# Attention block of a fused kernel: weighing moved two groups behind, ten exponential buffers, another order inside a group, rows normalised on ScalarE

## What was changed

- The weighing of group g - 2 (before: g - 1) stands in group g, and `probs` has ten buffers instead of eight.
- Inside a group PE's order was score, maximum, score, weighing, score, maximum, score, jobs. It is now two scores, maximum, weighing, two scores, maximum, jobs. The quad's output follows one group later.
- The rows of batches 1 to 3 are normalised on ACT (`Identity` with a scale and a bias), as four separate jobs in four consecutive groups, into the buffer that held the raw context. DVE did them as one job of four instructions. Batch 1's rows are made ahead of the first group.
- `xT`, `q` and `oT` of a batch begin up to a group later or earlier.

```diff
-            timed += [(max(g - 3.5, 0), ("xn", t)), (g + (0.5 if b else 2.5), ("xT", t))]
-            timed += [(g + x, ("q", t, n // 2, n % 2)) for n, x in enumerate((3, 4, 6, 7) if b else (4, 5, 6, 7))] + ...
+            timed += [(g - 6 + n, ("xn", t, n)) for n in range(QT)] * (b > 0) + [(g + 1.5, ("xT", t))]
+            timed += [(g + x, ("q", t, n // 2, n % 2)) for n, x in enumerate((4, 5, 6, 7))] + ...
...
-            timed += [(g + 2.2, ("oT", b - 1))] + ...
+            timed += [(g + 3.2, ("oT", b - 1))] + ...
...
-        steps = [("score", 4 * g)] + [("job", j) for j in tops[:1]] + [("score", 4 * g + 1)] + [("weigh", g - 1)] * (g > 0)
-        steps += [("score", 4 * g + 2)] + [("job", j) for j in tops[1:2]] + [("score", 4 * g + 3)]
-        return steps + [("job", j) for j in tops[2:] + rest]
+        steps = [("score", 4 * g), ("score", 4 * g + 1)] + [("job", j) for j in tops[:1]] + [("weigh", g - 2)] * (g > 1)
+        steps += [("score", 4 * g + 2), ("score", 4 * g + 3)]
+        return steps + [("job", j) for j in tops[1:] + rest]
...
-    NP = 8
+    NP = 10
...
+            if kind == "xn":                       # on ScalarE
+                b, t = j[1:]
+                if t == 0:
+                    act.wait_ge(*by_splitter(("c", b, 1)))
+                    act.wait_ge(shift_set, 1)
+                n = QT * b + t
+                nc.scalar.activation(rows[:, t, :], xt[:, n, :], ACT.Identity, scale=rstd[:, n:n + 1], bias=shift[:, n:n + 1]).then_inc(act_done, 1)
+                return
...
             if kind == "xn":                       # on VectorE
-                b = j[1]
-                if b > 0:
-                    dve.wait_ge(*by_pe(("xT", b - 1)))
                 for t in range(QT):
-                    last = nc.vector.tensor_scalar(xn[:, t, :], xt[:, QT * b + t, :], mv[:, QT * b + t, 0:1],
-                                                   rstd[:, QT * b + t:QT * b + t + 1], ALU.subtract, ALU.mult)
+                    last = nc.vector.tensor_scalar(attn[:, t, :], xt[:, t, :], mv[:, t, 0:1], rstd[:, t:t + 1], ALU.subtract, ALU.mult)
```

More of the change, by code:

```diff
@@ L54, in attention_order @@
     before += [("rate", 1), ("c", 1, 0), ("k", 1, 0, 0), ("k", 1, 0, 1), ("rope", 1, 0), ("c", 1, 1)] + maxes(0)
-    before += [*maxes(1)[:2], ("k", 1, 1, 0), *maxes(1)[2:AHEAD], ("k", 1, 1, 1), ("rope", 1, 1)]
+    before += [*maxes(1)[:2], ("k", 1, 1, 0), *maxes(1)[2:AHEAD], ("k", 1, 1, 1), ("rope", 1, 1)] + [("xn", 1, t) for t in range(QT)]
     timed = []
@@ L60, in attention_order @@
         if t < B:
-            timed += [(max(g - 3.5, 0), ("xn", t)), (g + (0.5 if b else 2.5), ("xT", t))]
-            timed += [(g + x, ("q", t, n // 2, n % 2)) for n, x in enumerate((3, 4, 6, 7) if b else (4, 5, 6, 7))] + [(g + 7.5, ("rope", t, 2))]
+            timed += [(g - 6 + n, ("xn", t, n)) for n in range(QT)] * (b > 0) + [(g + 1.5, ("xT", t))]
+            timed += [(g + x, ("q", t, n // 2, n % 2)) for n, x in enumerate((4, 5, 6, 7))] + [(g + 7.5, ("rope", t, 2))]
             timed += [(g + 13.2 + n, ("v", t, n // 4, n // 2 % 2, n % 2)) for n in range(8)]
@@ L67, in attention_order @@
         if b > 0:
-            timed += [(g + 2.2, ("oT", b - 1))] + [(g + x, ("oP", b - 1, n // 2, n % 2)) for n, x in enumerate((8, 10, 11, 12))]
+            timed += [(g + 3.2, ("oT", b - 1))] + [(g + x, ("oP", b - 1, n // 2, n % 2)) for n, x in enumerate((8, 10, 11, 12))]
     for quad in range(QUADS - 1):
-        timed.append((8 * quad + 9.1, ("out", quad)))
+        timed.append((8 * quad + (10.1 if quad < QUADS - 2 else 9.1), ("out", quad)))
     timed += [(GROUPS - 12.8, ("oT0", B - 1)), (GROUPS - 9.5, ("oP0", B - 1))]
@@ L83, in steps_of @@
         if g >= late:
-            return [("job", ("pair", g)), ("score", 4 * g + 2), ("score", 4 * g + 3), ("weigh", g - 1)] + [("job", j) for j in rest]
-        steps = [("score", 4 * g)] + [("job", j) for j in tops[:1]] + [("score", 4 * g + 1)] + [("weigh", g - 1)] * (g > 0)
-        steps += [("score", 4 * g + 2)] + [("job", j) for j in tops[1:2]] + [("score", 4 * g + 3)]
-        return steps + [("job", j) for j in tops[2:] + rest]
+            steps = [("weigh", g - 2)] * (g == late) + [("job", ("pair", g))]
+            return steps + [("score", 4 * g + 2), ("score", 4 * g + 3), ("weigh", g - 1)] + [("job", j) for j in rest]
+        steps = [("score", 4 * g), ("score", 4 * g + 1)] + [("job", j) for j in tops[:1]] + [("weigh", g - 2)] * (g > 1)
+        steps += [("score", 4 * g + 2), ("score", 4 * g + 3)]
+        return steps + [("job", j) for j in tops[1:] + rest]
     steps = [steps_of(g) for g in range(GROUPS)]
@@ L95, in attention_order @@
     for b in range(1, B):
-        assert index[("xT", b - 1)] < index[("xn", b)] and index[final(order, "q", b - 1)] < index[("xT", b)]
+        assert index[("xT", b - 1)] < index[("xn", b, 0)] and (b == 1 or index[("c", b, 1)] < index[("xn", b, 0)]) and index[final(order, "q", b - 1)] < index[("xT", b)]
         assert all(index[final(order, "v", b - 1, g)] < index[("c", b, g)] for g in range(2))
@@ L127, in cross_attention @@
     rstd = sb("rstd", [P, NT])
+    shift = sb("shift", [P, NT])
     xT_hi = sb("xT_hi", [P, KC, SQ], F32R)
@@ L150, in cross_attention @@
     rec = sb("rec", [P, 16])
-    attn, xn = sb("attn", [P, QT, D]), sb("xn", [P, QT, D])
+    attn = sb("attn", [P, QT, D])
+    rows = craw[:, :, :].rearrange("p k t -> p (k t)").rearrange("p (t d) -> p t d", t=QT)
     aT_hi = sb("aT_hi", [P, KC, SQ], F32R)
     aT_lo = sb("aT_lo", [P, KC, SQ], F32R)
-    mask_i, mask_s = attn[0:B * KT, 0, 0:P].bitcast(I32), attn[0:B * KT, 1, 0:P]
+    mask_i, mask_s = probs[0:B * KT, 8, 0:P].bitcast(I32), probs[0:B * KT, 8, P:2 * P]
     q_dram = nc.dram_tensor("q_pieces", [B, 3, 2, P, SQ], F32, kind="Internal").ap()
@@ L171, in cross_attention @@
     values_prepared, filled = sem("values_prepared"), sem("filled")
-    var_set, std_set = sem("var_set"), sem("std_set")
+    var_set, std_set, shift_set = sem("var_set"), sem("std_set"), sem("shift_set")
     dve_step, pool_step = sem("dve_step"), sem("pool_step")
@@ L185, in on_act @@
     def on_act(j):
-        return j[0] in ("w", "xT", "v", "mxt", "oT", "oT0", "oT1", "root0") or (j[0] in ("q", "k") and not turned_by_dve(j))
+        return j[0] in ("w", "xT", "v", "mxt", "oT", "oT0", "oT1", "root0") or j[0] == "xn" and j[1] > 0 or (j[0] in ("q", "k") and not turned_by_dve(j))
     def lo_by_pool(j):
@@ L191, in on_dve @@
     def on_dve(j):
-        return j[0] in ("xn", "xT", "max", "nm", "out", "oT", "oT0", "oT1", "oP", "oP1", "moments", "tile0", "again0", "rates0") or j in (("c", 0, 0), ("c", 0, 1)) or j in BY_DVE or (j[0] in ("q", "k") and turned_by_dve(j)) or (j[0] == "w" and not lo_by_pool(j))
+        return j[0] in ("xT", "max", "nm", "out", "oT", "oT0", "oT1", "oP", "oP1", "moments", "tile0", "again0", "rates0") or j in (("xn", 0),) or j in (("c", 0, 0), ("c", 0, 1)) or j in BY_DVE or (j[0] in ("q", "k") and turned_by_dve(j)) or (j[0] == "w" and not lo_by_pool(j))
     def on_pool(j):
@@ L320, in load_context @@
                 sp.wait_ge(*by_splitter(("c", *c_blocks[n - 1])))
+            if b > 1 and g == 0:
+                sp.wait_ge(*by_pe(("xT", b - 1)))
             sp.dma_start(craw[:, :, :], io["ctxT"][:, SK * b + 512 * g:SK * b + 512 * g + 512].rearrange("(k p) t -> p k t", p=P)).then_inc(c_in, 16)
@@ L512, in _ @@
             pool.wait_ge(*sets_stored([j for j in in_sets if set_of(*j[1:]) == i][-1]))
+        pool.wait_ge(*by_pe(("xT", B - 1)))
         pieces = []
@@ L627, in _ @@
         act.wait_ge(ones_in, 12 * 16)
+        for b in range(B):
+            act.wait_ge(shut_out[b], 16)
         act.wait_ge(*sets_stored(("rope", 0, 2)))
@@ L675, in statistics @@
             settle()
+            if i > 0:
+                nc.vector.scalar_tensor_tensor(out=shift[:, tiles], in0=mv[:, tiles, 0], scalar=-1.0, in1=rstd[:, tiles], op0=ALU.mult, op1=ALU.mult).then_inc(shift_set, 1)
         def masks():
@@ L886, in job @@
             if kind == "xT":
-                pe.wait_ge(*by_dve(("xn", j[1])))
+                pe.wait_ge(*(by_act(("xn", j[1], QT - 1)) if j[1] > 0 else by_dve(("xn", 0))))
+                xn = rows if j[1] > 0 else attn
                 for k in range(KC):
```

## What the kernel has to compute

```python
x = x + xattn(layernorm(x), ctx, ctx, mask)    # B=4, 512 queries, 1024 keys, D=256, 16 heads of 16
x = x + ffn(layernorm(x))                      # second block: small attention, router, 8 experts, top 2

def xattn(q, k, v, mask):
    query, key_ = rope(heads(q @ w_q.T)), rope(heads(k @ w_k.T))
    value = heads(v @ w_v.T)
    scores = where(mask == 0, -10000, query @ key_.T / sqrt(16))
    return merge(softmax(scores) @ value) @ w_o.T
```

## The kernel as it stood

| what | value |
|---|---|
| time, median of 3 runs | 805.15 us (803.58 to 807.09) |
| the profiled execution | 810.03 us, span 808.2 us |
| PE busy | 706.5 us (87%) |
| DVE busy | 567.1 us (70%) |
| ACT busy | 489.3 us (61%) |
| POOL busy | 356.2 us (44%) |

### Its profile

One profiled execution on the slowest core, in us unless ns is written; L12 is line 12 of the kernel. 1 busy time (PEld: TensorE's weight loads), 2 busy tenths in 40 slices (PEclk: granted clock), 3 DMA queues, 4 the chain that ended last, 5 costly groups with the idle time before them and its releaser, 6 DMA issues. The chain is left out here.

```text
span 808.2 us, 13501 instructions
## 1 busy us (share of the span) xinstructions
PE 706.5 (87%) x4402; PEld 432.6 (54%) x4402; DVE 567.1 (70%) x930; ACT 489.3 (61%) x968; POOL 356.2 (44%) x262
## 2 busy tenths in 40 slices
PE   3256699998999998999999999879976689999996
PEld 3152334444444443444433433557765579999996
DVE  4958878778688778887898893367974315555553
ACT  2010358786677776777877778576644036766773
POOL 4965515129413249156939930000056323444434
PEclk9775679999799998999999999999988599999999
DMA  9576247765857564237867830089357145633221
GB/s 263 186 230 169 96 150 224 226 161 164 267 162 245 149 210 143 79 128 243 267 249 269 278 139 2 2 302 419 75 104 286 49 110 135 124 40 41 32 33 20
DMA packets 59719, 130.73 MB, mean 162 GB/s; under 512 B 8868, under 2 KB 26308, under 8 KB 58196
## 3 DMA queue, kind: packets, MB, share of 16 engines
q1 hardware_dynamic: 33364, 72.86, 28.0%
q0 software_dynamic: 16848, 35.95, 17.3%
q10 hardware_dynamic: 9440, 21.06, 8.9%
HBM read 80.80 MB, written 69.39 MB: 186 GB/s over the span
## 5 line engine op out<-in xcount | busy, mean ns | idle before, releaser
L749 DVE TENSOR_REDUCE mx<-wide 128x2 f32<-128x1024 f32 x256 | 307.5, 1223 | 77.2 <-PE wide L903 75.8
L609 ACT ACTIVATE probs<-narrow 128x512 f32<-128x512 f32 x492 | 265.9, 599 | 87.7 <-PE narrow L942 86.3
L903 PE MATMUL wide<-kst,qst 49*128 49x512 f32 x512 | 181.6, 482 | 22.2 <-DVE mx L749 11.8
L942 PE MATMUL narrow<-qst,kst 51*128 51x512 f32 x492 | 190.3, 462 | 1.8 <-ACT probs L609 1.5
L942 PEld LDWEIGHTS narrow<-qst,kst 51*128 51x128 f32 x492 | 81.3, 191 | 136.1 <-issue 60.8
L957 PE MATMUL values<-probs,vaug 128*17 128x512 f32 x1024 | 139.7, 618 | 1.4 <-ACT probs L609 0.8
L1707 POOL DMA_INDIRECT out<-res,token x39 | 61.2, 1569 | 91.1 <-DMA out<-res,token 64.1
L903 PEld LDWEIGHTS wide<-kst,qst 49*128 49x128 f32 x512 | 74.2, 199 | 37.0 <-DVE mx L749 22.7
L454 POOL TENSOR_TENSOR turn_b<-turn_a,tab 128x1024 f32<-128x1024 f32 x10 | 24.0, 2404 | 71.8 <-ACT turn_a L603 71.3
L1239 POOL DMA_DIRECT2D out<-xt x4 | 5.5, 1377 | 113.6 <-DVE xt L1434 113.6
L1732 ACT ACTIVATE h_hi<-narrow 128x512 fp32r<-128x512 f32 x39 | 23.3, 599 | 41.4 <-PE narrow L1812 39.2
(11 more groups left out here) (287 smaller groups left out, 1369.0 us busy)
## 6 DMA issues: line engine op xcount, KB each, us to landing
list_rows<-in_w ACTq DMA_DIRECT2D x56, 342.0 KB, 4.7
kst<-k_pieces SPq DMA_DIRECT2D x14, 784.0 KB
k_pieces<-turn_a SPq DMA_DIRECT2D x16, 512.0 KB, 4.6
w_hi<-w_hi SPq DMA_DIRECT2D x16, 512.0 KB
w_lo<-w_lo SPq DMA_DIRECT2D x16, 512.0 KB
turn_a<-in_w POOLq DMA_DIRECT2D x11, 512.0 KB, 5.6
w_hi<-turn_b POOLq DMA_DIRECT2D x11, 512.0 KB, 3.0
w_lo<-turn_a POOLq DMA_DIRECT2D x11, 512.0 KB, 4.7
```

Of the source, the lines that this page charges most:

```text
L609: nc.scalar.activation(probs[:, n % NP, :], score_bank(n), ACT.Exp, scale=DK ** -0.5).then_inc(exp_done, 1)
L749: last = nc.vector.tensor_reduce(mx[quad % 2][:, qt, :, hp, kh], slot[:, :, :], axis=AX.X, op=ALU.max)
L903: last = nc.tensor.matmul(slot[:, i, :], qst[u % 3][r:r + R_MAX, h, P * qt:P * qt + P], kst[u % 3][r:r + R_MAX, h, 512 * kh:512 * kh + 512 ...
L942: nc.tensor.matmul(score_bank(n), kst[u % 3][r:r + R_ALL, h, P * kt:P * kt + P], qst[u % 3][r:r + R_ALL, h, :], start=True, stop=True).the ...
```

## Expected

TensorE was taken to bound the kernel between 120 and 480 us. From 805 us, 10.6 us at batches 2 and 3 came off, with perhaps 1 us gained at the start against 1 us of ScalarE work: about 794.5 us, 784 to 804.

## Timing with the edit

New time over old: 1.0038, so close to no change.

The changed kernel takes 809.34 us (median of 42 runs, 803.16 to 2069.67), the kernel before in the same rounds 806.61 us (42 runs). The ratio is 1.0038 with a 95% interval of 1.0022 to 1.0053: slower by 0.4%. (Executions in a slow state, such as the one of 2069.67 us, are left out of the ratio.) The forecast was 794.5 us, 784 to 804. The measured ratio lies within half a per cent of 1, a case that the forecast gave 0.10, and its interval lies on the slower side.

A forecast was written before the change was run, and what follows sets the result against it.

The forecast's parts named there:

- TensorE bounds the attention, and it stops where VectorE makes the normalised rows of a batch: Between 120 and 480 us TensorE is busy nearly without a gap, except two stops of 2.3 us at VectorE's normalised rows.
- the second stop: At batch 3, TensorE loses 2.3 us while VectorE makes the normalised rows; the clock is 0.50 after 312 us.
- What that gives: Taking rows off VectorE at batches 2 and 3 removes both 2.3 us stops and slow groups, together 10.6 us.
- the low clock: After each TensorE stop the granted clock is 0.50: about 199 to 211 us, and about 5 us after 312 us.
- The start: Ahead of the first exponentials, taking batch 1's rows off VectorE gains perhaps 1 us net.
- ScalarE has room for the rows, at a price of 1 us: Inside the groups and before, ScalarE gets some 5 us more work, mostly in free time; 1 us shows.
- I count zero for the new order: Inside groups, TensorE is full with a job; without one, two scores wait for three banks instead: net zero.
- The strongest way to the other side: In some 80 groups, adjacent scores wait about 0.25 us for three banks: 20 us lost, 814 us; slower had 0.08.
- Weighing two groups behind: Inside groups, the later weighing removes waits of a few tenths on exponentials, counted within a zero for the order.

## Looking back

### Why the prediction was wrong

The main cause of the measured outcome is the place of one maximum in the first half of a group. The change put it behind the second score, and that cost as much as all the rest of the change won. With only this maximum put back ahead of the second score the kernel took 793.00 us, 0.984 of the time before (0.979 to 0.989), against 1.0038 (809.34 us) as changed. With only the second half of the group put back it took 807.73 us and nothing was won.

- **TensorE bounds the attention, and it stops where VectorE makes the normalised rows of a batch: right.** In the window of the second stop TensorE was busy 2.68 of 5 us before and 4.57 us after, and the clock of 0.50 is gone at both places. (The rows stood behind the last maxima of the quad, not ahead of them, and held up the steps that turn the maxima into rows for the next scores; the wait is the one that was meant.) With the rows on ScalarE as the only change of substance the kernel took 793.57 us against 807.61 us.
- **What that gives, forecast at 10.6 us at batches 2 and 3 and 1 us at the start: right in kind, too small.** Eight groups around batch 2 went from 34.2 to 26.1 us and eight around batch 3 from 31.0 to 26.1 us, together 13.0 us. I had read the low clock as 12 and 5 us long; in the trace it lasts 13.7 us from 199.5 us on and 6.8 us from 312.1 us on. (A group without a job, put at 2.5 us at full clock, took 2.65 us.) The start was the term most underrated: group 4 began 5.5 us earlier. There VectorE needed 6.88 us for the four rows, TensorE waited 5.4 us behind them, and the clock of 0.50 lasted 17.1 us where it lasts 10.2 us now. With the rows alone moved these gains are 12.9 and 5.1 us, and the median falls by 14.0 us; stretches in between took back 2.6 us.
- **ScalarE has room for the rows, at a price of 1 us: not separated.** A row takes 0.60 us there, twelve 7.2 us where I had 5 us. Ahead of the first exponentials it shows: TensorE waits 3.5 us for one of them, where the longest such wait was 1.3 us. The stretches of groups 36 to 60 and 68 to 84 are 1.6 and 1.5 us longer in the run with the rows alone than before. The places of the transposes, query products and outputs moved in that run too, and no run tells these apart.
- **"I count zero for the new order": this is the step that failed.** I argued that a group with a job fills TensorE anyway and that a group without one trades one small wait for another. The first half is wrong: a group with a product of values went from 3.20 to 3.32 us. So is the second: a group without a job went from 2.65 to 2.83 us. The run that differs from the changed kernel only in the place of that maximum is 1.0038 - 0.9839 = 0.02 of the time faster, 16 us. In the two traces 11.3 us of the difference are spread over the groups outside 84 to 100, as the longer groups would have it. Of the 16 us some 3 us go with the clock: the 14 executions of the changed kernel with a mean granted clock of 0.942 to 0.945 took 804.3 to 808.5 us (median 806.5 us), the 12 with 0.926 to 0.934 took 810.7 to 814.8 us, and those with that maximum put back had 0.941 to 0.945 and took 792.3 to 794.0 us.
- **The strongest way to the other side, two neighbouring scores waiting for the ring of three banks, was the way it went, in part.** I priced it at 20 us, as 0.25 us in each of some 80 groups, and gave slower 0.08. The wait itself was sized right and counted too high: after, the second score waits for an exponential 25 times between 120 and 480 us, 6.0 us in all, 0.24 us each. That the whole came near 16 us is luck, since the groups with a job, 0.1 us longer each, and the slower clock make up the rest. It was read as one wait against another, and not as a loop. The loop runs third score, its exponential, second score of the next group in the same bank, weighing, third score. Before, a maximum stood ahead of the second score and ran while that score waited anyway. In the new order it stands between the second score and the weighing, which so starts 0.67 us after that score and not 0.42 us: 2.83 instead of 2.59 us a turn, with the weighing two groups behind in both.
- **Weighing two groups behind.** It does take a wait away. With the old order, a group without a job took 2.59 us with it and 2.66 us without it. In the time nothing of it can be measured: 792.62 and 793.57 us.
- **A second loss that was not foreseen.** In the profiled execution groups 84 to 100 took 53.8 us instead of 45.9 us; part of that is a stop of 2.5 us for rows of maxima that arrived 7 us after their transfer was issued, and 6.8 us at a clock of 0.50 behind it. With the maxima one group earlier the stop was gone from the trace and the median was 809.18 us, so it does not carry the outcome. With the maximum of the first half put back ahead of the second score this wait was 0.2 us; with only the second half of the group put back it was there again, 1.8 us at the longest. These are single traces, and why the order brings the stop is not shown.

### What to carry to other kernels

When work is reordered between engines that hand a few buffers round, write down the loop that paces a turn (buffer, consumer, next user of the buffer, back to the start) and sum its times; work that stands inside a wait of that loop is free, and the same work on the far side of the waiting instruction is paid each turn (here 0.25 us for a maximum of 0.6 to 0.7 us). An engine that is shown 96% busy can still be paced by such a loop: here TensorE's share between 120 and 480 us went from 97.5% (351.2 of 360 us) to 95.9% (345.3 of 360 us) while groups grew by 3 to 7%, and with the one maximum put back it was 98.8% (355.5 of 360 us). And test a change of several parts part by part: here one part was worth 14 us and another took all of it away.

### What the hardware showed beyond the forecast

A short stop of TensorE has no fixed price. Before the change, a stop of 2.3 us was followed by 13.7 us at a granted clock of 0.50 (1.2 GHz) although the windows from 200 to 210 us show TensorE busy 5.00 of 5 us, and the second stop of 2.3 us by 6.8 us. After, a stop of 2.5 us was followed by 6.8 us at 0.50, from 396.0 us on, which makes the mean 0.80 in 390 to 400 us and 0.86 in the next ten. With only the order of a maximum's two matmuls turned round, a stop of 1.9 us at the same quad left the clock at 1.00. Windows of these two kernels, first the one after:

```profile
390.00:400.00 10.00, 7.53 (x39) 2.61 (x43) 5.98 (x6) 5.64 (x11) 7.91 (x8) 0.80 1.01 296
400.00:410.00 10.00, 9.78 (x56) 3.50 (x52) 7.61 (x9) 6.47 (x13) 0.00 (x0) 0.86 0.59 238
```

```profile
390.00:400.00 10.00, 7.55 (x50) 2.48 (x50) 7.23 (x7) 6.79 (x13) 6.31 (x7) 1.00 1.03 314
400.00:410.00 10.00, 9.57 (x61) 3.53 (x59) 8.66 (x13) 7.00 (x14) 1.25 (x2) 1.00 0.48 190
```

TensorE was busy the same 7.5 us in the first window of both. The Trainium skill, page "TensorE: Matmul & The Clock Gate", section "What's actually happening", says that a gate sets the clock by how busy the engine has been recently. The fall behind a stop agrees with that. That the same busy time stands beside 0.80 once and beside 1.00 once shows that the busy time in such a row of the profile does not foretell it.

The other surprise is small: ScalarE made each of the twelve rows in 0.59 to 0.60 us, while VectorE took 3.42 us for the four of batch 2, 0.86 us each, and 6.88 us for the four of batch 1. Its sixteen rows took 0.40 to 2.5 us each. GpSimd was busy almost throughout both stretches (4.77 and 4.92 of 5 us around the rows of batch 2, 4.84 of 5 us from 95 to 100 us); whether that is the cause no run shows.
